# Two adaLN transformer layers on one core: constant matmuls in the planned gaps of TensorE before the experts

**Profile.** The page is one execution under the profiler, slowest core; times in us unless marked ns, Lnnn a source line. Parts: engine busy times, 40 slices in busy tenths (PEclk is TensorE's granted clock), DMA queues, the critical chain, the costliest instruction groups (busy, mean ns, idle before and its releaser), DMA issues. The chain is left out here.

```text
span 736.6 us, 12082 instructions
## 1 busy us (share of the span) xinstructions
PE 642.3 (87%) x4472; PEld 329.8 (45%) x4472; DVE 452.1 (61%) x915; ACT 334.5 (45%) x509; POOL 290.8 (39%) x323
## 2 busy tenths in 40 slices
PE   3437869849889999899999999999989899999997
PEld 2212212324223554234644456666655466665563
DVE  2319945664657876676745546685758756566553
ACT  0422048504656234654476566457443273742221
POOL 3643003111134341263444465166564434454554
PEclk9975559967999999999999999999999999999999
DMA  5587010410022700031062106243475611021210
GB/s 121 143 192 151 21 49 1 65 21 7 1 73 72 101 7 1 3 85 29 7 128 74 30 21 130 60 110 85 117 141 112 108 43 40 32 72 44 72 45 15
DMA packets 32155, 48.36 MB, mean 66 GB/s; under 512 B 5344, under 2 KB 19684, under 8 KB 30500
## 3 DMA queue, kind: packets, MB, share of 16 engines
q1 hardware_dynamic: 32096, 47.59, 28.3%
HBM read 39.60 MB, written 7.87 MB: 64 GB/s over the span
## 5 line engine op out<-in xcount | busy, mean ns | idle before, releaser
L773 POOL TENSOR_TENSOR hid_w<-hid,cw_all 128x512 f32<-128x512 f32 x128 | 165.3, 1292 | 161.6 <-DVE hid L1072 113.6
L980 DVE TENSOR_REDUCE M<-mb 128x2 f32<-128x768 f32 (+1 forms) x112 | 121.9, 1089 | 73.3 <-PE mb L1159 72.6
L1063 DVE SCALAR_TENSOR_TENSOR silu<-silu,gu 128x512 f32<-128x512 f32 x120 | 82.2, 685 | 104.8 <-ACT silu L888 104.3
L1112 PE MATMUL gu<-h_hi,w_hi 128*128 128x512 f32 x248 | 140.0, 565 | 7.3 <-DVE silu L1063 5.0
L1280 PE MATMUL y_ps<-hid_w,w_dn 128*128 128x512 f32 x272 | 141.4, 604 | 3.8 <-POOL hid_w L773 2.9
L862 ACT ACTIVATE probs<-eb 128x1024 f32<-128x1024 f32 (+1 forms) x112 | 102.9, 919 | 72.2 <-PE eb L1188 72.1
L888 ACT ACTIVATE silu<-gu 128x512 f32<-128x512 f32 x120 | 71.5, 596 | 112.3 <-PE gu L1114 103.7
L746 POOL TENSOR_SCALAR_AFFINE_SELECT probs<-probs 128x512 f32<-128x512 f32 x64 | 40.9, 639 | 172.1 <-ACT probs L862 172.1
L1114 PE MATMUL gu<-h_hi,w_lo 128*128 128x512 f32 x248 | 98.9, 399 | 0.0
L1113 PE MATMUL gu<-h_lo,w_hi 128*128 128x512 f32 x248 | 98.8, 398 | 0.0
L1072 DVE TENSOR_TENSOR hid<-silu,gu 128x512 f32<-128x512 f32 x120 | 82.1, 684 | 21.9 <-PE gu L1114 16.3
(11 more groups left out here) (153 smaller groups left out, 758.0 us busy)
## 6 DMA issues: line engine op xcount, KB each, us to landing
cw_all<-cw_dram SPq DMA_DIRECT2D x64, 256.0 KB, 3.5
w_raw<-wexp SPq DMA_DIRECT2D x17, 256.0 KB, 4.0
qs<-q_dram SPq DMA_DIRECT2D x32, 128.0 KB
q_dram<-q_parts SPq DMA_DIRECT2D x16, 192.0 KB, 2.8
k_dram<-k_parts SPq DMA_DIRECT2D x16, 192.0 KB, 3.2
ks<-k_dram SPq DMA_DIRECT2D x16, 192.0 KB
w_dn<-wexp SPq DMA_DIRECT2D x17, 128.0 KB, 3.6
qs<-q_dram SPq DMA_DIRECT2D x32, 64.0 KB
```

The lines of the kernel that those rows point to most:

```text
L773: pool.tensor_tensor(hid_w[:, unit(j, n) % HOLD, :], hid[:, n % 2, :], cw_all[:, i % RING, :], ALU.mult).then_inc(f_hw, 1)
L980: dve.reduce_max(M[:, t, pair, :], pair_of("max", n, j)[:, :, lo:hi], AX.X).then_inc(taking("max", n, j), 1)
L1063: dve.scalar_tensor_tensor(out=silu[:, n % 2, :], in0=silu[:, n % 2, :], scalar=1.0, in1=g_tile(j, n), op0=ALU.add, op1=ALU.mult).then_inc ...
L1112: pe.matmul(out_ps, w_hi[:, e, c0:c0 + P], h_hi[:], start=True, stop=False)
```

**Starting point.**

- time, median of 3 (lowest to highest): 738.96 us (737.72 to 743.27)
- the profiled execution: its time, its span: 738.34 us, 736.6 us
- TensorE busy: 642.3 us (87%), 4472 matmuls
- VectorE, ScalarE, GpSimd busy: 452.1, 334.5, 290.8 us
- mean granted TensorE clock: 0.934 of full

**Task.**

```python
mod = (_silu(L0_c) @ L0_wmod).reshape(L0_c.shape[0], 6, 1, -1)
sa, ca, ga, sb, cb, gb = (mod[:, 0], mod[:, 1], ...)
h = _layernorm(x, axis=-1) * (1 + ca) + sa
x = x + ga * _L0_attn_ref(h, ...)          # softmax(q k^T / sqrt(8)) v, 16 heads of 8
h = _layernorm(x, axis=-1) * (1 + cb) + sb
x = x + gb * _L0_ffn_ref(h, ...)           # 8 experts of 256, the best 2 per token, and 1 shared
...
# the same again for layer 1, with windowed attention and 8 experts without a shared one
```

**Change tried.** The planner notes, up to the first `g`, each planned gap on TensorE after time 14 and puts into it a step `spin` of as many matmuls as go into the gap at 0.23 us each: 269 matmuls in 66 gaps. Each multiplies a 128 x 128 identity in bf16 with itself, repeated to 512 columns, into `y_ps`; nothing reads the product. TensorE executes a `spin` in its queue straight after the step before the gap, and it waits for nothing. So that the identity is there in time, VectorE makes it (and `iota_f`) ahead of the modulation instead of after it, and TensorE waits for it before its first step.

```diff
--- before.py
+++ after.py
@@ -84,6 +84,7 @@
 
 BEGIN = 14
 PATIENCE = 0.05
+SPIN = 0.23
 STAGE_OF = {name: stage for stage, names in dict(
     start="norm xh xT hT qk qk_copy split mid low store v v_copy bias fold load", max="max take split_max max_T mT m_store m_load",
     exp="scores exp cut pv oT", out="out_T att att_T attT project gated",
@@ -269,7 +270,17 @@
             waits[x] -= 1
             if not waits[x]:
                 able[STEPS[x[0]][0]].append(x)
-    return sorted(out)
+
+    spins, at = [], BEGIN
+    for t, i, s in sorted(out):
+        if STEPS[s[0]][0] == "PE":
+            if s[0] == "g":
+                break
+            n = int((t - at) / SPIN)
+            if n > 0:
+                spins.append((at, -1, ("spin", n, 0)))
+            at = t + cost[s]
+    return sorted(out + spins)
 
 
 def order():
@@ -904,6 +915,10 @@
         @block.vector
         def _(dve):
             dve.memset(side[:], 0.0).then_inc(s_identb, 1)
+            dve.wait_ge(s_const, N_CONST)
+            dve.wait_ge(s_set, 1)
+            dve.tensor_copy(iota_f[:], iota_i[:])
+            dve.tensor_copy(ident_b[:], ident[:]).then_inc(s_identb, 1)
             dve.wait_ge(s_modps, 1)
             mod_ps = mb[:, 0, 0:LAYERS * 4 * B].rearrange("p (l w k b) -> p l w k b", l=LAYERS, w=2, k=2)
             for l in range(LAYERS):
@@ -929,11 +944,6 @@
             dve.wait_ge(s_gateT, 3)
             dve.scalar_tensor_tensor(out=gateT[:], in0=gateT_size[:], scalar=2.0, in1=gateT_sign[:],
                                      op0=ALU.mult, op1=ALU.mult).then_inc(s_gateT, 1)
-            dve.wait_ge(s_const, N_CONST)
-            dve.wait_ge(s_set, 1)
-            dve.tensor_copy(iota_f[:], iota_i[:])
-            dve.tensor_copy(ident_b[:], ident[:]).then_inc(s_identb, 1)
-
             for name, n, j in plan:
                 l, b = JOBS[j]
                 if name == "norm":
@@ -1094,6 +1104,7 @@
                 mm = pe.matmul(eb[:, 1, B * l:B * l + B], wmod_sb[:, l, 5, :], c_act[:, l, :], start=True, stop=True)
             mm.then_inc(s_gps, 1)
             pe.wait_ge(s_const, N_CONST)
+            pe.wait_ge(s_identb, 2)
 
             def window_scores(into, j, n, left, right):
                 i = j % STACKS
@@ -1115,7 +1126,10 @@
 
             for name, n, j in plan:
                 l, b = JOBS[j]
-                if name == "xT":
+                if name == "spin":
+                    for _ in range(n):
+                        pe.matmul(y_ps[:], ident_b[:], ident_b[:].unsqueeze(1).to_broadcast([P, T, P]), start=True, stop=True)
+                elif name == "xT":
                     if j == 0:
                         pe.wait_ge(s_mod, 2 * 2 * LAYERS)
                     wait_empty(pe, name, n, j)
```

**Estimate beforehand.** VectorE was taken to bound the maxima, then TensorE, starting at half clock, the score pass and first experts; 9 us gained less 5 lost leaves 4, so 735 us, between 727 and 746.

**After the run.** Change in run time: -0.76%.

| | before | after |
|---|---|---|
| median of 20 runs each (lowest to highest) | 739.78 us (736.73 to 746.18) | 735.53 us (729.37 to 743.60) |
| ratio, with its 95% interval | | 0.9924 [0.9896, 0.9952] |
| the profiled execution: its time, its span | 738.34 us, 736.6 us | 730.18 us, 728.5 us |
| mean granted TensorE clock of that execution | 0.934 | 0.992 |

A forecast was written before the change was run, and what follows sets the result against it.

The forecast's parts named there:

- the three gains: Full clock in the score pass, the first experts and the projection at 90 us: 4.4, 2.8 and about 2 us, together 9.
- the two losses: Added matmuls delaying the start by some 2 us and slowing the stage of maxima by 3 us: 5 us together.
- The score stage: Score pass, 100 to 120 us: full clock instead of a mean 0.73 saves about 4.4 us of 16.33 us busy.
- The projection before the maxima's store: Projection at 90 us, first half 2.08 us: both halves at full clock save about 2 us.
- The first experts: From 170 to 180 us: full clock instead of a mean 0.72 saves 2.8 us of 10.00 us busy.
- The first gap: Its 22 added matmuls take up to 9.5 us at half clock in 6.17 us idle: some 2 us late.
- The maxima: Stage starts slow; two added matmuls a step (0.86 us) make TensorE its bound until the clock rises: 3 us lost.
- A faster clock: From 60 to 80 us VectorE's maxima fill 19.73 of 20 us, so a faster TensorE clock gains nothing there.
- The earlier start: Behind 180 us TensorE is nearly always busy, so starting earlier should carry the gain to the end.
- The strongest way to a slower kernel: Clock stays at 0.50 through the maxima; some 60 added matmuls take 26 us, about 5 us idle: about 759 us.
- The price of one added matmul at full clock: For 512 columns, estimated at half of the 0.43 us from start to start at half clock.

**Why the prediction was right.**

**The main cause.** The gain is TensorE's clock. With the added matmuls the granted clock was 1.00 instead of 0.73 from 100 to 120 us and 1.00 instead of 0.72 from 170 to 180 us, and the stages from the first maximum to the second job's first scores took 115.4 us instead of 120.1 (116.0 in a second profile of the same kernel). With the earlier constants and no added matmuls the clock there was 0.71 and 0.67, the stages took 119.5 us, and the kernel 743.5 us: no gain. With only the 192 added matmuls that are planned ahead of 134 us, the scores got the full clock and the first experts did not; with only the 77 from there on it was the other way round; and the gains of the two, 2.3 and 1.8 us, add up to about that of the whole. The 4.7 and 4.2 us of the two profiles agree with the 4.25 us by which the medians differ.

**The sum.** The prediction was 9 us gained, 5 lost, 735 us; measured were 735.5 us. That the faster clock shortens the stages behind the filling held. The sizes did not: the three gains came to 5.4 us, the two losses to 0.7 (1.3 in the second profile). Both sides were some 4 us too large, and the errors cancelled, so that a forecast this close is luck.

- The score stage was to save 4.4 us, as lost clock times TensorE's busy time from 100 to 120 us. It saved 1.7. Part of that slow time stood ahead of the scores, where TensorE waited for the maxima and a load, and after the first 7 us of scores it was at full clock already. Within these 7 us ScalarE set the pace first: its first and fourth exponentials start 2.73 us apart before and after the change. Only behind the fourth does ScalarE wait for the slow TensorE (1.78 us before, 0.45 after). Lost clock is a gain only where nothing else ends the wait. The rows of ScalarE, before and then after:

```profile
104.43 1.02 ACT L862 ACTIVATE probs<-eb 128x1024 f32<-128x1024 f32 x1 [5.79 <-PE eb L1188]
...
107.16 1.04 ACT L862 ACTIVATE probs<-gu 128x1024 f32<-128x1024 f32 x1
109.98 0.81 ACT L862 ACTIVATE probs<-eb 128x768 f32<-128x768 f32 x1 [1.78 <-PE eb L1188]
```

```profile
103.52 1.02 ACT L873 ACTIVATE probs<-eb 128x1024 f32<-128x1024 f32 x1 [5.50 <-PE eb L1202]
...
106.25 1.04 ACT L873 ACTIVATE probs<-gu 128x1024 f32<-128x1024 f32 x1
107.74 0.81 ACT L873 ACTIVATE probs<-eb 128x768 f32<-128x768 f32 x1 [0.45 <-PE eb L1202]
```

- The projection before the maxima's store was to save 2 us. Both halves together went from 3.7 to 1.9 us, about as said, but the way from the projection's start to the first score matmul shortened by 1.3: VectorE had read the projection's result at 95.0 us, so that its bank was free for the next step, and the 14 matmuls put behind the projection ended only at 95.7, so 0.7 us of it were given back by the filling itself.
- The first experts were to save 2.8 us. Behind the first expert matmul 1.78 were saved. Another 0.67, which the prediction did not count, came ahead of it, from the output projection on; 2.45 together.
- The first gap, with its 22 added matmuls, was to cost 2 us. It cost nothing that reached the first projection. The 22 took 6.2 us, as the clock rose on the way, and ended when the transposes' input was ready (in the second profile 7.0 us, and the transposes began about 0.8 us late). ScalarE, which makes the input of the first projection, sat idle until 25.8 us for a load of weights in any case, so that TensorE still idled 4.46 us ahead of that projection (3.77 in the second profile).
- The maxima were to lose 3 us while the clock is low, since two added matmuls a step make TensorE the bound. They lost 0.73 (1.25 in the second profile). The stage did begin at half clock, after an idle of 6.58 us, and TensorE was its bound there, but only for some 4 us, until 61.3 us:

```profile
59.88 1.06 PE L1131 MATMUL y_ps<-ident_b 128*128 128x512 bf16 x2
...
61.43 0.59 PE L1131 MATMUL y_ps<-ident_b 128*128 128x512 bf16 x2
```

Two added matmuls take 1.06 us until 59.88 and 0.59 at 61.43. From there a step with its two added matmuls takes TensorE 0.92 to 0.98 us, no longer than a maximum takes VectorE (0.96 us on 768 columns, 1.22 on 1024), and VectorE sets the pace again. A faster clock was to be worth nothing within this stage, and was: with its added matmuls left out it ran at 0.50 and took 33.25 us, as before, against 33.98. But then the next projection ran at half clock too, and the first score came 14.33 us after that projection's start, not 12.23.

- The earlier start was to reach the end, since TensorE is nearly always busy behind 180 us. It did: from the second job's first score to the end the changed kernel took 556.2 and 557.1 us, no longer than the 559.5 before.

- The strongest way to a slower kernel, a clock that stays at 0.50 through the maxima (about 759 us), needed TensorE to be kept busy and not be granted more. It was busy 19.00 of 20 us from 60 to 80 us and was granted 0.97.

**The range.** It was 727 to 746 us. The executions of the changed kernel spread over 14 us, from 729 to 744, those before over 9, and two causes are seen, with the added matmuls and without them: loads at the start, with which the first maximum came at 56.8 to 60.6 us in the seven profiles, and dips of the clock behind 180 us. The median stayed well within the range.

The price of one added matmul at full clock, estimated at half of 0.43 us, the distance of two neighbours of 512 columns at half clock, was right: 14 of them fill 92.57 to 95.69 us, 0.223 us each. The Trainium skill, "TensorE: Matmul & The Clock Gate", section "Wait — 56ns, not 53.3ns?", gives 215.7 ns from start to start for 512 columns at full clock and 426.7 ns at half; this trace agrees with both to within a few per cent.

**What to carry to other kernels.**

Before a stretch in which TensorE is the bound, look at the granted clock with which it enters; if it enters at half, work thrown away in the idle time ahead of it can pay, even in a stage that another engine bounds, because the clock is carried over: here the filling of such a stage cost 0.7 us there and gave 2.1 behind it. Count as gain only the part of the slow time in which no other engine or load ends the wait, and size the filling to end before the real release, since a queue that runs in order makes the next real step wait behind it. When a result of 4 us stands against a spread of 10, take the stages between landmarks in the traces: under the same clock they repeated to 0.9 us or better, where whole spans moved by several.

**What the runs showed of the hardware that was not expected.**

A clock record can be wrong at the beginning. Before the change, the view gives a clock of 1.00 from 40 to 43 us; yet half of a projection there takes as long as at 90 us under a granted 0.50 (2.08 us), and twice as long as the same at 40 us after the change (1.02 us, the last line):

```profile
40.00:43.00 3.00, 2.55 (x3) 0.46 (x2) 0.00 (x0) 1.13 (x3) 2.70 (x6) 1.00 0.98 256
```

```profile
38.77 2.07 PE L1132 MATMUL mb<-hT_a,wq_sb 128*128 128x512 f32 x2 [0.87 <-ACT hT_a L802]
```

```profile
40.22 1.02 PE L1146 MATMUL mb<-hT_a,wq_sb 128*128 128x512 f32 x2
```

So in this trace durations tell the clock ahead of the first recorded fall, and the record does not; before the change, the clock at the start was lower than the page's clock row shows. The Trainium skill, "TensorE: Matmul & The Clock Gate", section "Seeing it yourself", warns that these clock events are unreliable on this chip and are to be held against a model; here a neighbour's duration was enough.

A stage can be busy and slow for long: before the change TensorE was busy 16.76 of 20 us from 60 to 80 us, and the clock stayed at 0.50 for all of it. With the added matmuls it was busy 19.00 of 20 us in that stretch, at 0.97. Whether the shorter idle times or the longer matmuls made the difference, no run shows.

The clock can fall without a long idle time. Before the change it was 1.00 from 145 to 151 us and 0.50 from 152 to 170 us, while the longest idle time of TensorE from 104 to 170 us was 1.05 us, as in this row:

```profile
155.71 0.50 PE L1156 MATMUL mb<-ks,qs 48*128 48x384 bf16 x2 [1.05 <-DVE M L980]
```
